# Criss-cross attention on one core: V stored once in the middle images, larger residual pieces, and the column turn split between two engines

### What does this kernel compute?

```python
q, k, v = (einsum('bchw,oc->bohw', gn(x), W) + b for W, b in ...)
e_row = einsum('bchw,bchi->bihw', q, k)
e_col = einsum('bchw,bcjw->bjhw', q, k)
e_col = where(diag, -inf, e_col)                      # a pixel is counted once
attn = softmax(concatenate([e_row, e_col], axis=1), axis=1)
a_row, a_col = attn[:, :w], attn[:, w:]
out = einsum('bihw,bchi->bchw', a_row, v) + einsum('bjhw,bcjw->bchw', a_col, v)
return x + out
```

### Which lines change?

In images 1 and 2 (`twice(b)` is false) V is stored only as `v_rows_scratch`, and the column pass reads it from there, 512 bytes for each row, column and chunk. The feed slots are used in another order, so that the two slots inside `region_w` are not the first filled and not the last used. Residual pieces grow from 512 KB to 1 MB; chunks 0 and 1 go in the projection, chunk 2 begins between the turns (one issue for every four turns), chunk 3 ends behind the joining of the statistics. GpSimd turns k_high as well as k_low; VectorE turns q alone. Of the 32 column score units 14 instead of 10 are shifted by their maximum on VectorE (a single exponential on ScalarE follows); the others have four biased exponentials on ScalarE. The twelve VectorE operations that prepare the next image's first group are spread over twelve units instead of running in one place.

```diff
-        SHIFTED = [u for u in range(NG) if u % 16 in (1, 4, 7, 10, 13)]
+        SHIFTED = [u for u in range(NG) if u % 16 in (1, 3, 6, 8, 10, 13, 15)]
...
+        def twice(b):
+
+            return b in (0, NB - 1)
+
+        def v_stores(b):
+
+            return 16 + 16 * NI * sum(1 + twice(b0) for b0 in range(b))
...
+        def feed_slot(at):
+
+            return (at + IN_W + 2) % FEED
+
+        def slot_uses(b, t):
+
+            return [at for at in range(len(feeds(b))) if feed_slot(at) == t]
+
         def feed_uses(b, t):
 
-            return len(range(t, len(feeds(b)), FEED))
+            return len(slot_uses(b, t))
...
-        PIECE = H * W // UNITS
+        PIECE = 2048
+        PIECES = H * W // PIECE
...
                         if kind == "v":
+                            into = v_feed[t].rearrange("p r t c -> p (r t c)")
                             if d == 0:
                                 src = v_rows_dram[lanes_at(c, 1), :, rows].rearrange("a w r n -> (a w) r n")
+                            elif twice(b):
+                                src = v_dram[:, lanes_at(c, 1), :, rows].rearrange("g a r w n -> g (a r) (w n)")
                             else:
-                                src = v_dram[:, lanes_at(c, 1), :, rows].rearrange("g a r w n -> g (a r) (w n)")
-                            sp.dma_start(v_feed[t].rearrange("p r t c -> p (r t c)"), src).then_inc(feed_in[t], 16)
+                                into = v_feed[t].rearrange("p r t c -> p r (t c)")
+                                src = v_rows_dram[lanes_at(c, 1), rows, 0:H].rearrange("a w h n -> h (a w) n")
+                            sp.dma_start(into, src).then_inc(feed_in[t], 16)
...
                     if turn:
                         for t in range(IN_W):
-                            kind, d, u = order[t + (feed_uses(b, t) - 1) * FEED]
+                            kind, d, u = order[slot_uses(b, t)[-1]]
...
-                def pair(j, q):
+                def pair(j, q, k):
                     for s in range(NS):
                         group(j, q, s)
                     if b > 0:
-                        residual(0, j * 2 + q)
+                        residual(k, j * 2 + q - k * PIECES)
 
                 group(0, 0, 1)
                 if b > 0:
                     for s in range(S):
                         pool.wait_ge(acc_out[s], STORED * b * KC + 16)
                     residual(0, 0)
-                pair(0, 1)
-                with pool.Fori(1, NI // 2) as j:
-                    for q in range(2):
-                        pair(j, q)
+                pair(0, 1, 0)
+                assert NI == 2 * PIECES
+                for k in range(2):
+                    with pool.Fori(max(k * NI // 4, 1), (k + 1) * NI // 4) as j:
+                        for q in range(2):
+                            pair(j, q, k)
...
+                def k_turn(out, rows, n):
+                    return nc.gpsimd.tensor_copy(
+                        out, rows[:, :, n * UR // 2:(n + 1) * UR // 2, :].rearrange("p h j e -> p j h e"))
+
+                for n in range(KEPT):
+                    k_turn(k_low_cols[n], k_low_pairs, n)
                 for n in range(UNITS):
-                    if n == KEPT:
+                    if n == UNITS // 4:
                         pool.wait_ge(v_done, V_AHEAD + (b + 1) * NG * R)
+                    if n == UNITS // 2:
+                        for s in range(NS):
+                            pool.wait_ge(v_stored[s], v_stores(b + 1))
+                    if n == 3 * UNITS // 4 and more:
+                        for s in range(NS):
+                            pool.wait_ge(stat_free[s], (b + 1) * NI + 1)
+                    if n % (UNITS // 4) == 0:
                         stand(pool, "pool")
-                    nc.gpsimd.tensor_copy(k_low_cols[n],
-                                          k_low_pairs[:, :, n * UR // 2:(n + 1) * UR // 2, :].rearrange("p h j e -> p j h e")
-                                          ).then_inc(k_low_ready, 1)
-                    if b > 0:
-                        residual(1, n)
+                    high = k_turn(qk_cols[:, n * UR // 2:(n + 1) * UR // 2, 1], k_high_pairs, n)
+                    if n >= KEPT:
+                        k_turn(k_low_cols[n], k_low_pairs, n).then_inc(k_turned, 1)
+                    else:
+                        high.then_inc(k_turned, 1)
+                    if b > 0 and n % 4 == 3:
+                        residual(2, n // 4)
                 if b > 0:
-                    for k in range(2, KC):
-                        for f in range(UNITS):
-                            residual(k, f)
+                    for f in range(UNITS // 4, PIECES):
+                        residual(2, f)
+                    residual(3, 0)
+                    pool.wait_ge(stack_in[1], (b + 1) * 3 * 16)
+                    for f in range(1, PIECES):
+                        residual(3, f)
...
-                    act.dma_start(v_dram[lanes_at(i * NS + s, 1)].rearrange("g k r w c -> w (g k r) c"),
-                                  v_tile[s].rearrange("p k r t c -> p (k r) (t c)")).then_inc(v_stored[s], 16)
+                    if twice(b):
+                        act.dma_start(v_dram[lanes_at(i * NS + s, 1)].rearrange("g k r w c -> w (g k r) c"),
+                                      v_tile[s].rearrange("p k r t c -> p (k r) (t c)")).then_inc(v_stored[s], 16)
...
+            def head_high(b, k):
+
+                if k == 0:
+                    dve.wait_ge(x_head, 16 * b + 16)
+                    dve.wait_ge(v_done, b * NG * R + R)
+                    stand(dve, "dve")
+                nc.vector.tensor_scalar(x_high[0][:, k], x_pair[0][:, k, 0:PIX], norm_scale[:, k:k + 1],
+                                        norm_bias[:, k:k + 1], ALU.mult, ALU.add).then_inc(first_parts, 1)
+
+            def head_wide(b, k):
+
+                wide = x_pair[0][:, k, 0:PIX]
+                dve.wait_ge(first_parts, 2 * b * KC + k + 1)
+                nc.vector.tensor_scalar(wide, wide, norm_scale[:, k:k + 1], norm_bias[:, k:k + 1],
+                                        ALU.mult, ALU.add).then_inc(first_parts, 1)
+
+            def head_low(b, k):
+
+                dve.wait_ge(first_parts, (2 * b + 1) * KC + k + 1)
+                last = nc.vector.tensor_tensor(x_low[0][:, k], x_pair[0][:, k, 0:PIX], x_high[0][:, k], ALU.subtract)
+                if k == KC - 1:
+                    last.then_inc(parts_ready[0], 1)
+
+            HEAD = [(part, k) for part in (head_high, head_wide, head_low) for k in range(KC)]
...
-                    for t in range(2):
-                        ins = nc.vector.tensor_copy(col_pairs[:, pairs, t, :],
-                                                    row_pairs[:, :, t, pairs].rearrange("p h j -> p j h"))
-                    ins.then_inc(qk_turned, 1)
+                    nc.vector.tensor_copy(col_pairs[:, pairs, 0, :], row_pairs[:, :, 0, pairs].rearrange("p h j -> p j h")
+                                          ).then_inc(q_turned, 1)
...
-                        if turn and u == NG // 2:
-                            head_parts(b + 1)
+                        if turn and u >= NG // 2 and u - NG // 2 < len(HEAD):
+                            part, k = HEAD[u - NG // 2]
+                            part(b + 1, k)
```

More of the change, by code:

```diff
@@ L103, in criss_cross_program @@
         k_low = c16[:, 0:H * W].rearrange("p (h w) -> p h w", h=H)
+        k_high_pairs = region_a[:].rearrange("p (h t j e) -> p h t j e", h=H, t=2, e=2)[:, :, 1]
         k_low_pairs = c16[:, 0:H * W].rearrange("p (h j e) -> p h j e", h=H, e=2)
@@ L217, in criss_cross_program @@
         row_exp_done = sem("row_exp_done")
-        qk_turned = sem("qk_turned")
-        k_low_ready = sem("k_low_ready")
+        q_turned = sem("q_turned")
+        k_turned = sem("k_turned")
         score_done = sem("score_done")
@@ L310, in wait_feed @@
             at = feeds(b).index((kind, d, u))
-            t = at % FEED
-            eng.wait_ge(feed_in[t], 16 * (b * KC * feed_uses(0, t) + c * feed_uses(b, t) + at // FEED + 1))
+            t = feed_slot(at)
+            eng.wait_ge(feed_in[t], 16 * (b * KC * feed_uses(0, t) + c * feed_uses(b, t)
+                                          + slot_uses(b, t).index(at) + 1))
             return t
@@ L399, in image @@
                 for s in range(NS):
-                    sp.wait_ge(v_stored[s], 32 * NI * (b + 1) + 32)
+                    sp.wait_ge(v_stored[s], v_stores(b + 1))
                 sp.wait_ge(logit_done, (b * 2 + 1) * UNITS)
@@ L410, in fill @@
                             x_heads(b + 1)
-                        t = at % FEED
+                        t = feed_slot(at)
                         ago = 0 if at >= FEED else 1
-                        kind0, d0, u0 = order[at - FEED] if not ago else order[t + (feed_uses(b, t) - 1) * FEED]
```

(20 more changed lines are left out.)

### Where does the old version spend its time?

One profiled execution on the slowest core, in us unless ns is written; L12 is line 12 of the kernel. 1 busy time (PEld: TensorE's weight loads), 2 busy tenths in 40 slices (PEclk: granted clock), 3 DMA queues, 4 the chain that ended last, 5 costly groups with the idle time before them and its releaser, 6 DMA issues.

```text
span 3687.9 us, 72461 instructions
## 1 busy us (share of the span) xinstructions
PE 2946.6 (80%) x25884; PEld 1948.8 (53%) x25884; DVE 2067.1 (56%) x3144; ACT 1275.9 (35%) x3168; POOL 1885.8 (51%) x1876
## 2 busy tenths in 40 slices
PE   0799997876899995866699997767779999673666
PEld 0344446776444445766544444656744444573555
DVE  8666668623666667523366668732345555852222
ACT  0233336632233335622233333633313333460222
POOL 0699981000599983100189996210049999314444
PEclk9999997998999996989799998788989999686788
DMA  9789970699899997899899998799978887789999
GB/s 378 277 304 320 306 260 28 244 394 402 313 324 340 329 296 145 237 350 396 338 310 339 329 335 225 158 287 378 385 269 261 247 258 224 159 198 307 371 383 369
DMA packets 560298, 1085.44 MB, mean 294 GB/s; under 512 B 31648, under 2 KB 294816, under 8 KB 559520
## 3 DMA queue, kind: packets, MB, share of 16 engines
q1 hardware_dynamic: 162864, 579.92, 42.0%
q10 hardware_dynamic: 369648, 402.97, 30.7%
q0 software_dynamic: 27648, 100.68, 15.4%
HBM read 678.71 MB, written 505.41 MB: 321 GB/s over the span
## 4 chain that ended last, share of the span: by engine, by line
PE 61%; DMA 18%; issue 6%; DVE 6%; POOL 3%; ACT 2%; SPq 0%; ACTq 0%; POOLq 0%; DVEq 0%
PE banks L550 56%; DMA region_w<-v_rows_scratch 7%; DMA feed_tiles<-v_rows_scratch 5%; DMA out_dram<-region_c 3%; DVE region_b L1024 2%; PE banks L575 2%; DMA region_w<-v_scratch 1%; POOL out_dram L480 1%; DMA feed_tiles<-x_dram 1%; DVE region_c L1042 1%; POOL region_c L523 1%; DVE region_a L1106 1%; ACT region_c L826 1%; ACT region_a L824 1%; PE banks L637 1%
## 5 line engine op out<-in xcount | busy, mean ns | idle before, releaser
L550 PE MATMUL banks<-region_w,region_b 128*128 128x512 f16 x6144 | 1404.4, 379 | 0.0
L550 PEld LDWEIGHTS banks<-region_w,region_b 128*128 128x128 f16 x6144 | 595.6, 98 | 710.5 <-issue 29.8
L1123 DVE SCALAR_TENSOR_TENSOR region_c<-banks,region_c 128x512 f32<-128x512 f32 x512 | 344.8, 691 | 780.1 <-PE banks L550 311.8
L550 PE MATMUL banks<-region_b,region_w 128*128 128x128 f16 (+1 forms) x3840 | 528.7, 300 | 117.1 <-DMA region_w<-v_scratch 58.9
L466 POOL TENSOR_SCALAR region_b<-region_b,vectors 128x512 f16<-128x512 f32 x240 | 182.4, 772 | 857.2 <-DMA region_b<-x_dram 706.5
L774 ACT ACTIVATE region_b<-banks 128x512 f16<-128x512 f32 x512 | 304.2, 599 | 813.4 <-PE banks L550 721.9
L994 DVE SCALAR_TENSOR_TENSOR region_b<-banks,region_b 128x512 f16<-128x512 f32 x512 | 352.5, 689 | 406.3 <-ACT region_b L774 402.0
L480 POOL DMA_DIRECT2D out_dram<-x_dram x192 | 169.1, 984 | 608.9 <-issue 536.5
L550 PEld LDWEIGHTS banks<-region_b,region_w 128*128 128x128 f16 x3840 | 310.8, 106 | 309.1 <-issue 113.1
L550 PE MATMUL banks<-region_a,feed_tiles 128*128 128x128 f16 x3936 | 282.9, 238 | 231.9 <-DMA feed_tiles<-v_rows_scratch 181.8
L550 PEld LDWEIGHTS banks<-region_a,feed_tiles 128*128 128x128 f16 x3936 | 259.6, 108 | 251.2 <-DMA feed_tiles<-v_rows_scratch 152.5
(11 more groups left out here) (123 smaller groups left out, 4128.0 us busy)
## 6 DMA issues: line engine op xcount, KB each, us to landing
region_b<-x_dram SPq DMA_DIRECT2D x156, 1024.0 KB, 8.5
v_rows_scratch<-region_b ACTq DMA_DIRECT2D x128, 1024.0 KB, 7.2
v_scratch<-region_b ACTq DMA_DIRECT2D x128, 1024.0 KB, 9.7
out_dram<-region_c ACTq DMA_DIRECT2D x256, 512.0 KB, 9.4
out_dram<-x_dram POOLq DMA_DIRECT2D x192, 512.0 KB, 8.6
feed_tiles<-v_rows_scratch SPq DMA_DIRECT2D x164, 512.0 KB, 8.8
feed_tiles<-v_scratch SPq DMA_DIRECT2D x160, 512.0 KB, 7.1
feed_tiles<-x_dram SPq DMA_DIRECT2D x64, 1024.0 KB, 8.7
```

What stands on the lines that cost most here:

```text
L550: last = pe.matmul(dst, left[a](k), right[c](k), start=(at == 0), stop=(at == len(passes) - 1))
L1123: nc.vector.scalar_tensor_tensor(out=part, in0=bank4[:, s].rearrange("p (r n) -> p r n", r=R), scalar=ATT_DOWN, in1=part, op0=ALU.mult, op ...
```

### How long did it take before?

| | |
|---|---|
| median of three runs | 3680.32 us |
| profiled execution: time, span | 3689.48 us, 3687.9 us |
| TensorE busy | 2946.6 us (80%) |
| VectorE busy | 2067.1 us (56%) |
| GpSimd busy | 1885.8 us (51%) |
| ScalarE busy | 1275.9 us (35%) |
| granted TensorE clock, mean | 0.913 |
| HBM traffic | 321 GB/s over the span |

### What was expected?

Projections were taken as bound by TensorE, with the gains behind them: about 50 (turn) + 75 - 30 (V) + 36 (image ends) = 131, less 15 for contention, giving 3565 us, from 3515 to 3625.

### Did it help?

The edit saved 3.5% of the run time.

The changed kernel takes 3555.82 us (median of 4 runs, 3542.2 to 3561.67) where the kernel before, in four runs, takes 3682.61: 0.9648 of it, with a 95% interval of 0.9615 to 0.9681. The prediction was 3565 us, within 3515 to 3625. The profiled spans are 3687.9 us before and 3550.0 after, and the 137.9 us between them can be given out to stages. A stage ends here with its last instruction of a kind: the projection with VectorE's last low part of V, the turn stage with the last column score, the join and exponentials with ScalarE's last exponential, the V stage with VectorE's last sum of the image (in image 3, the end of the span).

The account below looks back on a forecast made before the run.

Parts of the forecast that it names:

- turn stages: Stage after the projection: about 60 us in every image, 15 to 20 less in images 1 to 3; about 50 in all.
- V stages: Transfer-heavy stage: images 1 to 3 save some 25 us each, 75 in all, with 30 given back for slower loads.
- image ends: End of images 0 to 2: 12 us back each from VectorE's head operations and the weights wait, 36 in all.
- 30 back for the 512-byte loads: V stage: column V loads in 512-byte packets in images 1 and 2, giving back about 15 us each.
- the one chunk that moves: One residual chunk per image, 47 us of queue time, moves into the projection; images 1 to 3 save some 25 us.
- the strongest way to a slower time: V loads of 512 bytes at half rate cost about 85 us in two images, turn gains nothing: 3740; slower 0.09.
- storing V once was to empty transfer queues and nothing else: Projection: bound by TensorE, 390 busy of 390 us, so dropping one V store only empties transfer queues there.
- 14 us fewer of VectorE copies: Turn stage: VectorE loses 16 copies at 0.9 us each, 14 us, and gains four shift units, 5.5 us.
- Both waits that I had in the chain: End of images 0 to 2: 10 us in VectorE's twelve head operations and 8 us waiting for the weights.
- The 15 us allowed for VectorE and GpSimd slowing each other: Taken off the summed gain of 131 us because GpSimd and VectorE slow each other.

### Why was the prediction right?

The time and the direction were right; the near hit is luck. Each of the sum's three terms had the right sign and the wrong size (turn stages 50 us less predicted and 18.6 measured, V stages 45 and 96, image ends 36 and 4.5), 21 us in the joins had no term, and the errors cancelled. The largest gain was expected in the turn stages and came in the V stages.

**The main cause.** The change is faster because the traffic that adds the residual x to the output of images 0 to 2 has left the V stages of images 1 to 3, which are bound by transfers (DMA share 0.95 and more). The last piece of it was issued 102, 89 and 68 us inside those stages before and 7 to 10 us ahead of them after, and they fell from 303.0, 297.4 and 397.1 us to 273.7, 272.0 and 353.2. That is 99 of the 137.9 us between the profiled spans. Another 16 are in the joins of images 1 to 3, where the statistics go to DRAM and back beside the same traffic: TensorE's waits for their return fell from 29.3 to 13.7 us in sum. The eight kernels that were profiled have different amounts of the residual's queue time in those three stages:

| kernel | residual's queue time in the V stages of images 1 to 3, us | these V stages, us |
|---|---|---|
| before | 126 | 998 |
| before, with 1 MB pieces | 17 | 890 |
| changed, with V stored twice everywhere | 0 | 878 |
| before, with V stored once in images 1 and 2 | 125 | 1017 |
| changed, with the chunks at their old places | 60 | 941 |
| changed, with 512 KB pieces | 23 | 912 |
| changed, with the old turn | 0 | 904 |
| changed | 0 | 899 |

The first three store V twice in every image, the last five once in images 1 and 2. In either set the V stages shorten by some 0.95 us for every us of queue time that leaves them, from the first row to the last (0.6 to 1.2 from one row to the next). The two sets lie 19 us apart with the old order of the feed slots and 21 with the new one, so that order is not what shortened them.

No part was a gain when it was tried alone in the kernel before: 1 MB pieces took 3680.1 us against 3683.2 (no difference), V stored once took 3711.4 against 3687.3 (slower). Each carries some of the whole: with the chunks put back to their old places the changed kernel took 3631.5 us (76 more), with V stored twice again 3626.1 (70 more), with pieces of 512 KB 3588.6 (33 more), and all three are still faster than before, by 52, 57 and 95 us. The large pieces alone shorten the V stages by 108 us in sum and give 78 back in the projections, where the second V store lands late, and 27 in the joins; the dropped store alone clears a queue for which TensorE does not wait and costs time in the column loads. The changed placement alone, in the kernel before, was not tried, nor were the feed-slot order and the spread head operations by themselves.

**The V stage: predicted 75 less and 30 back for the 512-byte loads, 45 net; measured 96.** The direction was right and both sizes were off. I credited the one chunk that moves with 25 us an image, though the same paragraph has it at 47 us of queue time, and gave no reason for the rest. What had run inside the V stages was 45, 40 and 41 us of it, nearly one chunk each, and all of it left: in image 1, 33 issues of 512 KB behind the turns became 7 of 1 MB, all of them before the V stage. Without the cost of the loads the three stages fell by 118 us, where 75 were predicted. The 512-byte loads cost less than the 15 us predicted for each image: 8.9 and 10.8 us by the kernel that stores V twice, 7.3 and 11.9 by the one that only drops the store. The 85 us an image of the strongest way to a slower time did not come near.

**The projection: storing V once was to empty transfer queues and nothing else.** True for the kernel before (423.6 us with it, 423.7 without), and wrong for the change: with the 1 MB pieces in the projection, both stores cost 465 us instead of 424. The prediction names the dropped store beside the moved chunk, but gives it no price; it is what pays for the placement.

**The turn stage: predicted 50 less before contention; measured 18.6.** About 60 us in every image was forecast, and that came (55.1, 60.4, 60.6, 61.1). The step that failed is the length before: 74 us in image 1 was read from a stretch that takes in 5 us on either side of the stage, and 80 in images 2 and 3 stood on no row; the stages took 64.1, 67.5 and 67.2 us. The gain comes from the fewer blocking issues: with the old division of the copies and exponentials, but the new residual places and sizes, the turn stages of images 1 to 3 took 27 us less than before (that of image 0, which has no such issues, took 57.4 instead of 57.0), and the whole kernel 3547.3 us, its ratio within the interval of the changed one. Moving k_high to GpSimd and four more shifted units to VectorE gave nothing. My 14 us fewer of VectorE copies assumed that the rest keep their time. VectorE's 32 copies took 27.4 us in image 0 and 31.2 in image 1 before, and its 16 copies 20.3 and 25.7 us after, means of 1273 and 1613 ns. Most still take 0.75 us; a few last several times as long beside a run of GpSimd copies. The timeline of the changed kernel with 512 KB pieces shows the worst one, in image 1:

```profile
1387.61 13.41 DVE L1081 COPY region_b<-region_a 128x512 int32<-128x512 int32 x1
1387.62 1.34 POOL L532 COPY feed_tiles<-region_c 128x1024 f16<-128x1024 f16 x1
...
1398.58 1.88 POOL L532 COPY region_w<-region_c 128x1024 f16<-128x1024 f16 x1
1400.94 0.68 DVE L1098 TENSOR_REDUCE region_c<-banks 128x4 f32<-128x512 f32 x1
```

One VectorE copy lasts 13.41 us, while GpSimd runs eleven copies with nothing but two issues between them, and ends within a microsecond of them. The Trainium skill, page "SBUF — State Buffer", section "SBUF: two separate sides", says that a VectorE copy in a two-port mode and a GpSimd instruction take the shared port pair as an exclusive lock, and that the other one "fully blocks" for the whole instruction. The trace agrees that the two get in each other's way, and shows more than one instruction's worth: the copy outlasts a whole run of them. No row tells the mode of the copy, and the lock itself was not isolated in a run. In the kernel before, where GpSimd turned only k_low, the longest VectorE copy in image 1's turn took 5.03 us, in the changed kernel 8.38.

**The image ends: predicted 36 less; measured 4.5 behind the V stages, and nothing in image 0.** Image 0's V stage and its way to the next projection took 277.5 us together before and 278.4 after. Both waits that I had in the chain did go: the weights' load was issued at 926.64 instead of 942.76, and the twelve head operations no longer stand in one place. The next wait took over. In the changed kernel's timeline ScalarE starts the next image only when the last output store has landed, and the first group of the projection starts behind it:

```profile
920.66 17.91 ACTq L891 DMA_DIRECT2D out_dram<-region_c  x9
947.79 0.20 ACT L780 ACTIVATE vectors<-vectors 128x1 f32<-128x1 f32 x1 [53.08 <-DMA out_dram<-region_c]
```

The chain shows the other half: the head operations, spread out, are followed one by one by VectorE's sums, and TensorE waits for these:

```profile
921.65 0.82 DVE region_b L990
922.47 0.59 DVE region_c L1175
923.06 0.70 DVE region_b L990
...
935.08 8.70 PE banks L593 x48
943.78 8.28 issue
```

The step that failed is to credit each wait of a chain as if nothing stood behind it. Before, ScalarE's release at 952.41 had nearly coincided with the weights.

**The sum.** Predicted 131 less 15; measured 137.9 between the profiles and 126.8 between the medians. About 51 us too little in the V stages and 21 in the joins that had no term stand against about 31 too much in the turn stages and 32 at the image ends, and the projections grew by 3. The 15 us allowed for VectorE and GpSimd slowing each other is not a term that can be checked alone: the turn stages came out at the forecast 60 us with that slowing in them.

### What carries over to other kernels?

When a background stream runs beside a stage that transfers bound, ask how much of its queue time falls inside that stage: here nearly all of what left it was gained. Then look at the stage that the stream moves into, since here pieces of double the size cost 39 us in a projection that was bound by TensorE. Try the parts of such a change together as well as alone: neither part tried alone was a gain, and taking any of three from the whole cost 33 to 76 us. Before a wait in the chain is counted as a gain, look for what is released next after it, and before a copy is moved to GpSimd, look at what VectorE copies at the same time. Measure the length before from the ends of the stage, not from round numbers around it.

### What was not expected of the hardware?

Doubling a residual piece from 512 KB to 1 MB, with the same bytes in the projection and both V stores, turned a projection of 423.7 us at DMA share 0.97 into one of 462.8 us. The accumulating queue's packets take 596 ns there instead of 329 (608 in the changed kernel). The Trainium skill, page "DMA: Bandwidth & Descriptors", section on queues, rings and completion order, says that each DMA engine goes round its queues a packet at a time. By that rule a plain queue would wait twice as long for its turn behind an accumulating packet of double the time; the runs show the late V stores, 19.9 us to landing beside a 1 MB piece where 17.2 were needed beside 512 KB, but not that this is why. In that kernel each stall follows one of the pieces, which come once in four groups. With V stored twice in the changed kernel a piece comes every two groups, and the stalls still come every four; why not with each piece, and why the next two V stores take 2.4 and 2.2 us to issue, stays open.

A stall of 3.6 us costs TensorE more than itself: in the 4 us behind the one looked at, the granted clock was 0.57, near its lower level of 1.2 GHz. Seven stalls in a projection came to 39 us, 5.6 each: 24.9 us of waiting, and the rest is about what the mean granted clock of 0.97, instead of 1.00, costs over 462.8 us (14 us, an estimate).
